# Halving the last eight units of a streamed statistics pass in an 8-core normalise, quantise and 1x1-convolution kernel

## What was changed

The last eight stream units are taken as sixteen halves of 128 x 1024 from a tensor of their own, `halves`, without padding. The two halves of a unit share a slot, each with a load semaphore of its own. A half's mean is taken by VectorE with a matrix of one value, ScalarE writes its squares to PSUM and not over the data, and the slot is given back when ScalarE has read it. Own units of `WHOLE` start at stream unit 149 (was 159) and end behind 205 (was 215). The statistics are closed in five steps (the own batches each by itself, stream columns to 140, to 180, and the rest) where there were two. The slot of the folds takes the sixth own load, not the third.

```diff
-FOLD_SLOT_TURN = 2
-CLOSED_LATE = 6
+FOLD_SLOT_TURN = 5
-WHOLE_FROM = 159
+WHOLE_FROM = 149
+CLOSED = (140, 180)
+HALF = UNIT // 2
+HALF_FOLD = FOLD // 2
+HALVED_UNITS = 8
...
+    items += [("half", UNITS + m) for m in range(HALVES)]
...
+    closings = [(slice(0, CLOSED[0]), None), (slice(CLOSED[0], CLOSED[1]), None), (slice(CLOSED[1], N), None)]
+    closings = [(None, SPLIT), closings[0], closings[1], (None, WHOLE), closings[2]]
...
+            if item[1] == UNITS - 1:
+                reductions += [("mean", UNITS), ("mean", UNITS + 1)]
+            elif UNITS < item[1] < N - 1:
+                reductions.append(("mean", item[1] + 1))
             reductions += [("squares", item)] + owed[:1]
...
+        half_squares = [product[:, 2 + b, :] for b in range(2)]
...
+                elif old is not None and old[0] == "half":
+
+                    sp.wait_ge(squared, squared_at[old])
                 elif old is not None:
 
                     sp.wait_ge(reduced, reduced_at[old])
...
-                for f in range(PAIRS):
+                for f in range(1 if item[0] == "half" else PAIRS):
...
+                if item[0] == "half":
+
+                    act.wait_ge(half_mean_ready, n - UNITS + 1)
+                    if n < UNITS + 2:
+
+                        act.wait_ge(squared, squared_at["own", WHOLE, UNITS_OF - 1])
+                    else:
+
+                        act.wait_ge(reduced, reduced_at["half", n - 2])
+                    nc.scalar.activation(half_squares[n % 2], held(item), ACT.Square, bias=neg_means[:, col],
+                                         accum_out=square_sums[:, col]).then_inc(squared, 1)
...
+                    nc.vector.tensor_reduce(peaks[:, n:n + 1], held(item) if n < UNITS else half_squares[n % 2], AX_X,
                                             ALU.max).then_inc(reduced, 1)
...
+                elif what == "mean":
+                    n = item
+                    dve.wait_ge(item_summed, at_item["half", n] + 1)
+                    nc.vector.tensor_reduce(neg_means[:, n:n + 1], parts_ps[n % 2][:, 0:HALF_FOLD], AX_X,
+                                            ALU.add).then_inc(half_mean_ready, 1)
...
+                    for at in range(0, ADDED, HALF_FOLD):
+                        mm = pe.matmul(to[:, 0:HALF_FOLD], neg_mean_half.broadcast_to([P, P]),
+                                       folded[i % 2][:, at:at + HALF_FOLD], start=at == 0, stop=at + HALF_FOLD == ADDED)
```

More of the change, by code:

```diff
@@ L50, with preact_quant_conv_kernel @@
 CLIP = 8.0
-def preact_quant_conv_kernel(nc, own, others, weight, out):
+def preact_quant_conv_kernel(nc, own, others, halves, weight, out):
     OWN_BATCHES, UNITS_OF = own.shape[0], own.shape[1]
@@ L67, in preact_quant_conv_kernel, with side @@
     SPLIT, WHOLE = 0, 1
[L70 to L75, removed]
+    UNITS = others.shape[0]
+    HALVES = halves.shape[0]
+    N = UNITS + HALVES
+    own_after = {("own", t, j): first + max(j - 1, 0) * every
+                 for t, first, every in ((SPLIT, SPLIT_FROM, SPLIT_EVERY), (WHOLE, WHOLE_FROM, WHOLE_EVERY))
+                 for j in range(UNITS_OF)}
     items = []
-    for n in range(N):
+    for n in range(UNITS):
         items.append(("stream", n))
-        items += after.get(n, [])
+        items += [item for item, at in own_after.items() if at == n]
+    items += [("half", UNITS + m) for m in range(HALVES)]
     at_item = {item: i for i, item in enumerate(items)}
-    assert max(after) < SOON - 2 and SPLIT_FROM + (UNITS_OF - 2) * SPLIT_EVERY < WHOLE_FROM
+    assert HALVES % 2 == 0 and UNITS % 2 == 0
+    def side(item):
+        return item[1] % 2 if item[0] == "half" else 0
+    ended = [own_after["own", t, UNITS_OF - 1] + 1 for t in (SPLIT, WHOLE)]
+    closings = [(slice(0, CLOSED[0]), None), (slice(CLOSED[0], CLOSED[1]), None), (slice(CLOSED[1], N), None)]
+    closings = [(None, SPLIT), closings[0], closings[1], (None, WHOLE), closings[2]]
+    sums_after = {ended[t] + 1: t for t in (SPLIT, WHOLE)}
+    peaks_after = {ended[t] + 2: t for t in (SPLIT, WHOLE)}
+    std_after = {ended[t] + 6: t for t in (SPLIT, WHOLE)}
+    product_after = {(ended[t] + 3 if cols is None else cols.stop + 1): k for k, (cols, t) in enumerate(closings[:-1])}
+    assert list(product_after) == sorted(product_after) and ended[WHOLE] + 6 < N and ended[WHOLE] < UNITS
     squares = []
@@ L102, in preact_quant_conv_kernel @@
     assert not owed
-    reduced_at = {item: n + 1 for n, (_, item) in enumerate(reductions)}
+    reduced_at = {item: n + 1 for n, item in enumerate(item for what, item in reductions if what != "mean")}
     turn = list(range(FOLD_SLOT))
-    slot_of, fill_of, emptied, fills = {}, {}, {}, [0] * SLOTS
+    slot_of, fill_of, emptied, fills = {}, {}, {}, [[0] * SLOTS for _ in range(2)]
     last_in = {}
     def place(item, s):
-        fills[s] += 1
-        slot_of[item], fill_of[item], emptied[item] = s, 16 * fills[s], last_in.get(s)
-        last_in[s] = item
+        fills[side(item)][s] += 1
+        slot_of[item], fill_of[item], old = s, 16 * fills[side(item)][s], last_in.get(s)
+        if item[0] == "half" and old[0] == "half":
+            old = ("half", old[1] - 1 + side(item))
+        emptied[item] = old
+        if item[0] != "half" or side(item):
+            last_in[s] = item
     for item in items:
-        s = turn.pop(0)
+        s = turn[0] if item[0] == "half" and side(item) == 0 else turn.pop(0)
         place(item, s)
+        if item[0] == "half" and side(item) == 0:
+            continue
         if not (item[0] == "own" and (item[1] == WHOLE or item[2] >= UNITS_OF - KEPT)):
@@ L153, in held @@
         def held(item):
+            if item[0] == "half":
+                return slots[:, slot_of[item], side(item) * HALF:(side(item) + 1) * HALF]
             return slots[:, slot_of[item], :]
@@ L178, in preact_quant_conv_kernel @@
         folded = [fold_room(PAIRS * ADDED) for b in range(2)]
[L181 to L184, removed]
+        OWN = slice(N, N + OWN_BATCHES)
+        COLS = N + OWN_BATCHES
+        LATE_COLS = closings[-1][0]
         neg_means = stage1(COLS)
         square_sums = stage1(COLS)
-        peaks = stage1(COLS + 1)
+        peaks = stage1(COLS + 2)
         var_eps = stage1(COLS)
-        recip_var = stage1(COLS)
         stats = carve(sb("stats", [P, STATS]))
@@ L192, in preact_quant_conv_kernel @@
                                            for _ in range(3))
-        neg_shift, neg_rest, own_max, own_min, shift_sq, std, recip_std = (stats(OWN_BATCHES) for _ in range(7))
+        neg_shift, neg_rest, own_max, own_min, shift_sq, std, recip_std, recip_own = (stats(OWN_BATCHES) for _ in range(8))
         affine, act_affine = (stats(2 * OWN_BATCHES).rearrange("p (k t) -> p k t", k=2) for _ in range(2))
@@ L196, in preact_quant_conv_kernel @@
         eps = stats(1)
+        neg_mean_half = stats(1)
         amax = stats(6)
@@ L234, in preact_quant_conv_kernel @@
         stored = [sem(f"stored{s}") for s in range(SLOTS)]
+        right_loaded = {s: sem(f"right_loaded{s}") for s in sorted({slot_of[item] for item in items if side(item)})}
         pair_folded = sem("pair_folded")
@@ L256, in preact_quant_conv_kernel, with columns_of @@
         combined = sem("combined")
+        def columns_of(k):
+            cols, t = closings[k]
+            return slice(N + t, N + t + 1) if cols is None else cols
         def width(u):
@@ L267, in load_of @@
         def load_of(item):
-            return loaded[slot_of[item]], fill_of[item]
+            return (right_loaded if side(item) else loaded)[slot_of[item]], fill_of[item]
         block = ctx.enter_context(nc.Block())
@@ L292, in _ @@
             for item in items:
-                source = own[item[1], item[2]][:, 0:UNIT] if item[0] == "own" else others[item[1]][:, 0:UNIT]
+                if item[0] == "own":
+                    source = own[item[1], item[2]][:, 0:UNIT]
+                else:
+                    source = others[item[1]][:, 0:UNIT] if item[0] == "stream" else halves[item[1] - UNITS]
                 wait_emptied(item)
@@ L328, in _ @@
             pool.memset(eps[:, :], GN_EPS).then_inc(filled, 1)
-            pool.wait_ge(filled, 5)
+            pool.memset(neg_mean_half, -1.0 / group_size).then_inc(filled, 1)
+            pool.wait_ge(filled, 6)
             for m in (ident, ident_bf):
@@ L356, in _, with close_variances @@
                 act.dma_start(w_dup[h:P:2, :], weight).then_inc(w_loaded, 16)
-            act.wait_ge(filled, 5)
+            act.wait_ge(filled, 6)
             nc.scalar.activation(amax[:, 5:6], eps[:, :], ACT.Sqrt)
-            def close_variances(n, at):
-                act.wait_ge(var_made, n)
+            def close_variances(k):
+                at = columns_of(k)
+                act.wait_ge(var_made, k + 1)
                 nc.scalar.activation(var_eps[:, at], var_ps[:, at], ACT.Identity,
@@ L402, in _ @@
[L402 to L407, removed]
```

(150 more changed lines are left out.)

11 lines of the change are left out of this document (3 added, 8 removed).

## The computation

```python
g = x.reshape(B, 32, C // 32, H, W)                 # 32 groups of 2 channels
y = (g - mean(g)) / sqrt(var(g) + 1e-5)             # per batch and group
xc = clip(y, -8, 8)
s = max(max(abs(xc)), 1e-8) / 127                   # one scale for the whole tensor
xq = clip(round(xc / s), -127, 127) * s
wq = ternary(w) * (mean(abs(w)) per output channel)
out = x + conv1x1(xq, wq)
```

## Where the time went without the edit

| | before |
|---|---|
| time, median of 3 runs | 952.38 us (950.92 to 953.31) |
| the profiled execution's own time | 945.46 us |
| its span (slowest core, core 4) | 943.9 us |
| spans of the 8 cores | 940.2 to 943.9 us |
| busy: VectorE, ScalarE, GpSimd, TensorE | 757.0, 719.8, 641.7, 634.4 us |
| DMA: bytes, mean rate | 315.22 MB, 334 GB/s |
| 1 MB issues: stream, own loads, stores | 224, 44, 28 (and 8 stores of 512 KB) |
| granted TensorE clock, mean of the cores | 0.921 to 0.926 |

### Its profile

One profiled execution on the slowest core, in us unless ns is written; L12 is line 12 of the kernel. 1 busy time (PEld: TensorE's weight loads), 2 busy tenths in 40 slices (PEclk: granted clock), 3 DMA queues, 4 the chain that ended last, 5 costly groups with the idle time before them and its releaser, 6 DMA issues.

```text
span 943.9 us, 9594 instructions; the slowest of 8 cores (940.2 to 943.9 us)
## 1 busy us (share of the span) xinstructions
PE 634.4 (67%) x2185; PEld 362.5 (38%) x2185; DVE 757.0 (80%) x469; ACT 719.8 (76%) x1040; POOL 641.7 (68%) x527
## 2 busy tenths in 40 slices
PE   3877667677776777677777767766776777366660
PEld 2544444444444444444444444544444444100000
DVE  2888877788887788778777777988898888899990
ACT  2979778778887778778788869877787788588760
POOL 4988778788887888778788877887887888000000
PEclk9999999999999999999999999999999999655555
DMA  8999999999999999999999999999999999989998
GB/s 274 342 343 338 329 345 340 339 334 343 341 342 326 341 339 336 333 345 342 331 340 342 345 331 341 342 341 327 343 340 340 332 342 306 318 302 326 349 350 301
DMA packets 43989, 315.22 MB, mean 334 GB/s; under 512 B 5024, under 2 KB 5024, under 8 KB 6048
## 3 DMA queue, kind: packets, MB, share of 16 engines
q1 hardware_dynamic: 43776, 314.59, 97.9%
q10 hardware_dynamic: 160, 0.03, 0.0%
HBM read 281.05 MB, written 33.55 MB: 333 GB/s over the span
## 4 chain that ended last, share of the span: by engine, by line
SPq 52%; DMA 22%; DVE 11%; issue 6%; ACT 3%; PE 2%; POOL 2%; DVEq 0%; ACTq 0%; POOLq 0%
SPq L295 51%; DMA slots<-others 18%; DVE slots L562 7%; DMA slots<-own 5%; DVE levels L509 2%; POOL slots L350 2%; PE product L594 2%; ACT slots L400 1%; ACT levels L418 1%; DVE levels L553 1%; PE product L620 1%; DVE stats L525 0%; ACT product L397 0%; SPq L287 0%; DVE stats L471 0%
## 5 line engine op out<-in xcount | busy, mean ns | idle before, releaser
L350 POOL TENSOR_TENSOR slots<-slots 128x512 f32<-128x512 f32 x512 | 639.8, 1273 | 161.6 <-DMA slots<-others 129.8
L594 PE MATMUL product<-slots,levels 128*128 128x256 f32 x2048 | 567.1, 401 | 222.1 <-POOL slots L350 186.8
L509 DVE TENSOR_REDUCE levels<-slots 128x1 f32<-128x2048 f32 x224 | 508.7, 2283 | 147.7 <-ACT slots L400 146.7
L594 PEld LDWEIGHTS product<-slots,levels 128*128 128x128 f32 x2048 | 352.0, 191 | 436.8 <-issue 408.0
L400 ACT ACTIVATE slots<-slots,levels 128x2048 f32<-128x2048 f32 x224 | 448.6, 2003 | 21.3 <-ACT product L397 0.8
L397 ACT ACTIVATE product<-product 128x256 f32<-128x256 f32 x224 | 82.2, 367 | 137.2 <-PE product L594 135.6
L525 DVE TENSOR_REDUCE stats<-slots 128x1 f32<-128x2048 f32 x64 | 145.5, 2276 | 0.0
L418 ACT ACTIVATE levels<-slots,stats 128x1024 int16<-128x1024 f32 (+1 forms) x66 | 79.4, 1213 | 18.5 <-PE product L620 17.3
L620 PE MATMUL product<-levels,w_lhsT 128*128 128x512 bf16 x128 | 65.1, 608 | 37.3 <-DVE levels L553 37.2
L562 DVE SCALAR_TENSOR_TENSOR slots<-product,stats,slots 128x1024 f32<-128x1024 f32 (+1 forms) x66 | 82.2, 1246 | 1.2 <-PE product L620 0.9
L372 ACT ACTIVATE product<-slots,stats 128x2048 f32<-128x2048 f32 x32 | 62.5, 1954 | 0.5 <-ACT product L381 0.2
(11 more groups left out here) (61 smaller groups left out, 22.0 us busy)
## 6 DMA issues: line engine op xcount, KB each, us to landing
slots<-others SPq DMA_DIRECT2D x224, 1024.0 KB, 33.4
slots<-own SPq DMA_DIRECT2D x44, 1024.0 KB, 32.9
out<-slots SPq DMA_DIRECT2D x28, 1024.0 KB, 23.6
out<-slots SPq DMA_DIRECT2D x8, 512.0 KB, 3.6
slots<-weight ACTq DMA_DIRECT2D x2, 16.0 KB, 7.9
```

The source lines that it names most:

```text
L350: pool.tensor_tensor(folded[i % 2][:, to:to + ADDED], held(item)[:, a:a + ADDED], held(item)[:, b:b + ADDED], ALU.add).then_inc(pair_folde ...
L509: nc.vector.tensor_reduce(peaks[:, OWN_BATCHES + n:OWN_BATCHES + n + 1], held(item), AX_X, ALU.max).then_inc(reduced, 1)
L594: mm = pe.matmul(to, sums, folded[i % 2][:, at:at + FOLD], start=opens and at == 0, stop=closes and at + FOLD == PAIRS * ADDED)
```

## Expected

The prediction took the DMA queues to bound the kernel where the change acts. Filling 3 us of idle time around the stream's end and 1.5 us behind the first stores gave 952.4 - 4.5 = 947.9 us, between 943.5 and 952.5.

## On the chip

About level: a run takes 0.24% less time than it did.

The changed kernel takes 950.12 us (median of 9 runs, 949.21 to 951.58) against 952.35 us (median of 9, 950.15 to 954.13) of the kernel before in the same comparison: ratio 0.9976, 95% interval 0.9965 to 0.9988. That is 2.3 us, or 0.24%, less.

A forecast was written before the change was run, and what follows sets the result against it.

The forecast's parts named there:

- The end moves only by idle DMA time that is filled.: Whole kernel: DMA queues are full nearly everywhere, so a shorter engine chain is worth no more than the idle time filled.
- The shorter chain: Behind the last fold, to the first level: halves shorten the engine chain from 15.1 us to about 9 us.
- 3 us of the first set: Holes around the end of the stream, where slots come back late: estimated at 3 us, all taken as gain.
- 1.5 us of the second: Holes behind the first stores, where only finished pieces feed the queues: some 3.5 us estimated, 1.5 us taken as gain.
- the sum: Forecast total: 952.4 us less 4.5 us, from 3 us of the first holes and 1.5 us of the second, gives 947.9.
- The change gives the last slots back behind ScalarE.: End of the stream: slots return behind ScalarE, not VectorE, offered as a reason the holes fill; no separate size given.
- About 9 us: Last fold to first level: 6 us less than before, own loads some 3 us sooner, stores some 6 us sooner.
- The way to the other side: Halved loads at nine tenths rate for 25 us, VectorE falling behind: gives back 4.5 us and more, 954 us; slower 0.09.

## Looking back

### Why the prediction was right in direction and came out too large

The prediction was 947.9 us, 4.5 us below the 952.4 of before, in a range of 943.5 to 952.5. Measured were 950.1 us, in the range. The likeliest outcome it named, faster by over 0.3% (chance 0.62), did not come; the gain is 0.24%, which is the outcome within 0.3% (0.29), though the interval, 0.12 to 0.35%, reaches past that bound. That the time lies in the range is partly luck: a gain that was sized too small and a loss that was left out offset each other.

The main cause of the result: the change fills holes in DMA work worth 6.5 us around and behind the end of the stream (790 to 850 us), and opens a new one worth 4.2 us ahead of it (750 to 790 us). Both come mostly from one line, which ends the own units of the second batch at stream unit 205 and not 215. With that line alone the first stretch fell from 335.5 to 304.4 GB/s, the second rose from 302.6 to 327.6, and the kernel took 954.52 us against 955.18, within noise of the kernel before.

- **"The end moves only by idle DMA time that is filled."** This held in the main. Bytes moved between 750 and 850 us, more than before, were 0.80 MB for the whole change (2.4 us at 339 GB/s, 2.3 measured), 0.26 MB for own units early alone (0.8 and 0.8), -0.35 MB with own units late again (-1.0 and -1.4), and 0.51 MB with the slot of the folds taken third again (1.5 and 1.5). Three runs fit worse: 3.1 us by bytes and 1.7 measured with a half's slot given back behind VectorE, 1.0 and 0.0 with seven turning slots (net of their extra load), 1.9 and 3.4 with two halved units. So the count gives the direction, and the size to about 1.5 us. The shorter chain itself, from 15.1 to about 9 us between last fold and first level, is not shown to be the gain. With halving cut from eight units to two that distance was 11.5 us and the time was no worse (0.9964 of before, against 0.9976). The Trainium skill, in DMA: Bandwidth & Descriptors, Specifications, gives about 358 GB/s as the HBM limit of a core. Over the 40 us under the stores from 860 to 900 us the traces agree, with 355.6 GB/s before and 350.5 after as means of the cores; over 10 us they can lie above it, with 376.5 GB/s in 830 to 840 us after.
- **"I take 3 us of the first set and 1.5 us of the second."** The first size was about right and the second too small. Around the end of the stream, 790 to 820 us, the rate rose from 292.9 to 331.8 GB/s, 1.17 MB or 3.4 us; behind the first stores, 820 to 850 us, from 312.5 to 347.8 GB/s, 1.06 MB or 3.1 us. Both sets closed wholly (share 1.00 from 790 to 850 us), where the prediction had put the second at 3.5 us and took 1.5.
- **The step that failed is one that the sum leaves out.** The prediction counted what moves with the own units (sums, peaks, the long reciprocal) as work out of the way. It did not count that an own unit of the second batch holds its slot from its load until it is quantised and stored. From stream unit 205 on only six slots turn, ten units longer than before. Loads were then in flight 8.6 us and not 14.6 (core 4), and 750 to 790 us ran at 300.0 GB/s and not 335.5, which is 4.2 us. With both sizes as the traces have them the sum reads 952.4 - 6.5 + 4.2 = 950.1 us, an agreement closer than the count is good for. Own units early in the otherwise old kernel showed that loss by themselves (304.4 GB/s), and with the own units ending at 213 in the changed kernel it was nearly gone (330.0 GB/s), but so was the gain behind (300.4 GB/s from 790 to 850 us), and the kernel took 1.0015 of before. That the few turning slots are the reason is supported, not settled: with seven the rate was 313.0 GB/s.
- **"The change gives the last slots back behind ScalarE."** This was named first among the reasons, and it carries nothing that can be measured. With a half's slot given back behind VectorE the kernel took 0.9982 of before, against 0.9976, with full queues from 790 to 850 us. A half's maximum ends only 1.5 us behind its squares.
- **"About 9 us" between last fold and first level** was right (9.4 us as a mean of the cores, 9.1 on core 0). Counted from the last fold, stores did come 6 us sooner: the first was issued 13.1 us behind its end, and 18.9 us before the change. The first load of an own unit again was issued 11.9 us ahead of that end and not 5.4, so 6.5 us sooner and not 3. In time from the start, on the mean of the cores, both came later, own loads at 800.5 against 798.1 us and the first store at 825.5 against 822.4, because the slow stretch ahead pushed the end of the stream back and the traced execution of before was a fast one. (The slot of the folds takes the sixth own load, where the prediction says fifth; nothing hangs on it.)
- **The way to the other side** had halved loads at nine tenths of the rate and VectorE falling behind. Neither is seen: 790 to 810 us, where halves landed, ran at 329.0 GB/s (317.4 and 341.0 in its two parts, the first 6% under the 336.9 of the stream), and with two halved units in the place of eight at 330.0; and two halves took 2.9 us on VectorE. What did give time back was another thing. The Trainium skill says in Perfetto Trace Analysis, DMA Optimizations, that splitting DMAs may help if the DMA engines are generally idle. Here they were not, with share 1.00 under the halves, and eight halved units in the place of two made nothing faster; no run here tests idle engines.

What stays open: own units early alone gave 0.9992 of before and the whole change 0.9976. The two intervals overlap, and between them stand the closings in five steps, the halves and the fold slot's place. With two halved units the kernel was no slower than with eight, and the fold slot's place measured 0.8 us, within noise. The closings were not tried alone, nor the rest of the change without any halves, so no run shows that halves give anything. Open too is what ends the shortage of loads: with own units early alone the rate was 299.9 GB/s in 770 to 790 us and 335.5 in 790 to 810, with six slots turning in both. Before the change the last own load was issued at 764.9 us (core 4), and 790 to 810 us ran at 286.1 GB/s, so part of what the change fills may be the same hole in its old place.

### What to carry to other kernels

Where data that is kept shares its slots with a ring, moving its loads earlier shrinks the ring for longer. Count the turning slots in each stage, and read the time from issue to landing, which says how many loads are in flight. Forecast a kernel that DMA bounds in bytes: sum the rate over each stretch that the change touches, ahead of its target as well as behind it, and check the count on several runs, as here it was off by up to 1.5 us. What an edit is named for may carry none of its gain that can be measured, so try its smallest number alone first; here a single constant made both sides of the balance.

### What the runs showed of the hardware

The DMA share understated the loss where few loads were in flight. In 750 to 790 us, as means of the cores, the share fell from 0.991 to 0.949 (4%), while the rate fell from 335.5 to 300.0 GB/s (11%). The 1 MB loads by themselves landed sooner, in 8.6 us and not 14.6 (medians of core 4). Other runs go the same way, but not in strict order: 16.3 us in flight and 330.0 GB/s, 13.1 us and 313.0, 10.3 us and 304.4. Time in flight does not set the rate alone.

Loads in rows of 4 KB were not seen to be slower than those in rows of 8 KB by more than the traces differ. With eight halved units 790 to 810 us ran at 329.0 GB/s (share 1.00), and with two, where fewer of the loads there were halves, at 330.0. Within it the rate was uneven, 317.4 and then 341.0 GB/s, so a stretch of 10 us is too short to judge by.
